# Expert and fc2 weights multiplied on chip, and one product for the routed latents

**Profiler page.** One profiled execution on the slowest core, in us unless ns is written; L12 is line 12 of the kernel. 1 busy time (PEld: TensorE's weight loads), 2 busy tenths in 40 slices (PEclk: granted clock), 3 DMA queues, 4 the chain that ended last, 5 costly groups with the idle time before them and its releaser, 6 DMA issues.

```text
span 146.2 us, 2379 instructions; the slowest of 8 cores (145.7 to 146.2 us)
## 1 busy us (share of the span) xinstructions
PE 139.0 (95%) x810; PEld 114.3 (78%) x810; DVE 108.8 (74%) x209; ACT 105.9 (72%) x258; POOL 84.6 (58%) x84
## 2 busy tenths in 40 slices
PE   7899999999999999999999999999999999999960
PEld 5586865588888888887888888888888787879960
DVE  0524999496944857999898797788888987895433
ACT  4112899793758698899998998899999871877200
POOL 3200999994069496424763636715656683999401
PEclk9999999999999999999999999999999999999999
DMA  4899999996252799990982955929529790000002
GB/s 140 119 392 376 305 343 352 219 184 232 87 195 92 217 276 269 316 361 2 260 305 90 278 220 209 280 89 272 238 87 256 265 374 25 4 0 0 0 0 72
DMA packets 5339, 28.50 MB, mean 195 GB/s; under 512 B 592, under 2 KB 848, under 8 KB 2384
## 3 DMA queue, kind: packets, MB, share of 16 engines
q1 hardware_dynamic: 5328, 28.36, 61.5%
HBM read 28.10 MB, written 0.26 MB: 194 GB/s over the span
## 4 chain that ended last, share of the span: by engine, by line
PE 89%; DVE 7%; ACT 1%; issue 1%; DVEq 0%
PE bank L443 15%; PE bank L448 15%; PE bank L444 15%; PE bank L431 9%; PE bank L702 4%; PE bank L462 3%; PE bank L712 3%; PE bank L688 2%; PE bank L687 2%; PE bank L708 2%; PE bank L691 2%; PE bank L623 2%; PE bank L709 2%; PE bank L519 2%; PE bank L503 2%; PE bank L574 1%
## 5 line engine op out<-in xcount | busy, mean ns | idle before, releaser
L366 POOL TENSOR_TENSOR lo_w<-raw,hi_w 128x512 fp32r<-128x512 f32 (+1 forms) x53 | 70.9, 1360 | 36.2 <-DVE lo_w L1026 26.6
L852 ACT ACTIVATE hi_w<-raw 128x512 fp32r<-128x512 f32 (+1 forms) x84 | 47.2, 638 | 0.0
L1026 DVE TENSOR_TENSOR lo_w<-raw,hi_w 128x512 fp32r<-128x512 f32 x39 | 30.0, 806 | 0.0
L443 PE MATMUL bank<-hi_w,xTh 128*128 128x512 f32 (+1 forms) x52 | 20.9, 404 | 0.2 <-ACT xTh L852 0.2
L444 PE MATMUL bank<-lo_w,xTh 128*128 128x512 f32 (+1 forms) x52 | 19.9, 384 | 0.0
L448 PE MATMUL bank<-hi_w,xTl 128*128 128x512 f32 (+1 forms) x52 | 18.3, 386 | 0.0
L959 ACT ACTIVATE x_p<-bank,x_nb 128x256 f32<-128x256 f32 x32 | 14.8, 475 | 2.3 <-DVE x_nb L1187 2.2
L1187 DVE TENSOR_REDUCE x_nb<-bank 128x2 f32<-128x512 f32 x16 | 11.0, 689 | 6.2 <-PE bank L691 6.1
L443 PE MATMUL bank<-hi_w,OTh 128*128 128x512 f32 (+1 forms) x36 | 13.8, 387 | 0.0
L1026 DVE TENSOR_TENSOR PTl<-bank,PTh 128x512 fp32r<-128x512 f32 x16 | 10.7, 686 | 4.0 <-ACT PTh L852 3.8
L444 PE MATMUL bank<-lo_w,OTh 128*128 128x512 f32 (+1 forms) x36 | 13.1, 370 | 0.0
(11 more groups left out here) (154 smaller groups left out, 295.1 us busy)
## 6 DMA issues: line engine op xcount, KB each, us to landing
raw<-w_q_dram SPq DMA_DIRECT2D x8, 1024.0 KB, 11.6
raw<-w_o_dram SPq DMA_DIRECT2D x8, 1024.0 KB, 9.9
raw<-w_up_dram SPq DMA_DIRECT2D x2, 1024.0 KB, 8.2
raw<-w_dn_dram SPq DMA_DIRECT2D x2, 1024.0 KB, 9.2
raw<-w_sq_dram SPq DMA_DIRECT2D x4, 256.0 KB, 7.3
raw<-w_xk_dram SPq DMA_DIRECT2D x1, 1024.0 KB, 10.1
raw<-w_xv_dram SPq DMA_DIRECT2D x1, 1024.0 KB, 12.7
raw<-w_so_dram SPq DMA_DIRECT2D x1, 1024.0 KB, 15.2
```

The costliest lines, as they stand in the source:

```text
L366: gp.tensor_tensor(lo_w[s][:, tile(c, t)], raw[s][:, tile(c, t)], f32(hi_w[s][:, tile(c, t)]), ALU.subtract).then_inc(g_wlo, 1)
L443: pe.matmul(dst, l, hi_w[s][:, cols], start=start and n == 0, stop=False)
L852: return act.activation(dst, src, ACT.Copy, scale=scale)
L1026: return dve.tensor_tensor(dst, src, f32(hi_part), ALU.subtract)
```

**Old kernel.**

| what | us |
|---|---|
| time, median of 3 (lowest, highest) | 148.36 (148.29, 148.48) |
| span of the profiled execution, slowest core | 146.2 |
| spans of the 8 cores | 145.7 to 146.2 |
| PE busy | 139.0 (95%) |
| PE weight load busy | 114.3 (78%) |
| DVE busy | 108.8 (74%) |
| ACT busy | 105.9 (72%) |
| POOL busy | 84.6 (58%) |

**Computes.**

```python
x = x + ffn(_layernorm(x))            # the third normalisation

# ffn(h), with HID, INT, LAT, NE, K = 512, 1024, 256, 8, 2
logits = h @ gate_w                   # 512 x 8
routing_weights, _ = top_k(logits, K)
g = relu(h @ up_w) ** 2               # 512 x 1024
shared_out = g @ down_w               # 1024 x 512
x_latent = h @ fc1_w                  # 512 x 256
expert_out = x_latent @ expert_w      # 256 x 256
moe_out = expert_out * sum(routing_weights)
routed_out = moe_out @ fc2_w          # 256 x 512
return layernorm(shared_out + routed_out) * gamma + beta
```

**Change tried.** The host passes the expert weights transposed. On chip, expert x fc2 (256 x 256 by 256 x 512) is computed in twelve matmuls of 512 columns (`combine`), its two results go to banks 3 and 5, and ScalarE and VectorE write their high and low halves into the unused columns of fc2's slot. The latents are multiplied by the routing sum before they are transposed, and go through the combined weights in one product. fc2 is loaded behind fc and ahead of up0, and the tiles of the last chunks are handed out anew.

```diff
           + [name for u in range(GROUPS - 3) for name in (f"o{u}", f"q{u + 3}")]
-          + [f"o{u}" for u in range(GROUPS - 3, GROUPS)] + ["fc", "up0", "up1", "dn0", "dn1", "f2"])
+          + [f"o{u}" for u in range(GROUPS - 3, GROUPS)] + ["fc", "f2", "up0", "up1", "dn0", "dn1"])
...
-TILES = {c: (0, 1) if c in ("fc", "f2") else (0, 1, 2, 3) for c in SPLIT}
+TILES = {c: {"fc": (0, 1, 2), "f2": (0, 1)}.get(c, (0, 1, 2, 3)) for c in SPLIT}
+EXPERT = slice(KC * FW, KC * FW + LC * LAT)
...
 ACT_STEP += [[tiles("o5", 0), tiles("o5", 1, 2, 3), tiles("o6")],
-             [tiles("o7", 0), tiles("o7", 1, 2, 3), tiles("fc") + tiles("up0", 0, 1)],
-             [tiles("up0", 2), tiles("up0", 3) + tiles("up1", 0), tiles("up1", 1, 2, 3)]]
-
-ACT_LATE = [tiles("dn0", 0, 1), tiles("dn0", 2, 3) + tiles("dn1", 0), tiles("dn1", 1, 2), tiles("dn1", 3), tiles("f2")]
+             [tiles("o7", 0), tiles("o7", 1, 2, 3), [("fc", 2), ("f2", 0), ("f2", 1), ("fc", 0)]],
+             [[("fc", 1)], tiles("up0", 0, 1), tiles("up0", 2, 3) + tiles("up1", 0)]]
...
+ACT_LATE = [tiles("up1", 1, 2), tiles("up1", 3) + tiles("dn0", 0, 1), tiles("dn0", 2, 3), tiles("dn1", 0), tiles("dn1", 1, 2, 3)]
...
-DVE_LATE = [tiles("up1", 2) + tiles("dn0", 1), tiles("dn0", 3), tiles("dn1", 1), tiles("f2", 1)]
+DVE_LATE = [tiles("up1", 2), tiles("dn0", 1), tiles("dn0", 3), tiles("dn1", 1)]
...
 POOL_STEP += [[tiles("o6", 0, 1), tiles("o7", 0, 1)],
-              [tiles("fc") + tiles("up0", 0), tiles("up0", 3) + tiles("up1", 0, 1)]]
-POOL_LATE = tiles("up1", 3) + tiles("dn0", 0, 2) + tiles("dn1", 0, 2, 3) + tiles("f2", 0)
+              [[("fc", 2), ("f2", 0), ("f2", 1)], tiles("fc", 0, 1) + tiles("up0", 0, 3) + tiles("up1", 0)]]
+POOL_LATE = tiles("up1", 1, 3) + tiles("dn0", 0, 2) + tiles("dn1", 0, 2, 3)
...
         def tile(c, t):
+            if (c, t) == ("fc", 2):
+                return EXPERT
             n = WIDTH.get(c, D)
             return slice(t * n, (t + 1) * n)
+
+        def combined(a):
+
+            return slice((LC + a) * D, (LC + a + 1) * D)
...
-            gp.wait_ge(v_moeT, 1)
+            gp.wait_ge(v_hT, 2)
             gp.tensor_tensor(xb[:], x_res, bet[:], ALU.add).then_inc(g_xb, 1)
...
-            def value_products(dst, cols, pair, lo_count):
+            def combine(steps):
+
+                for a, k in steps:
+                    low_rows, low_cols, b = ((0, 0, 0), (0, 1, 0), (0, 0, 1), (0, 1, 1), (1, 0, 0), (1, 0, 1))[k]
+                    if k == 0:
+                        pe.wait_ge(*lo_done("fc", 2))
+                    if k in (0, 2):
+                        pe.wait_ge(*lo_done("f2", b))
+                    first = EXPERT.start + b * LAT + a * P
+                    op = pe.matmul(bank[(3, 5)[a]][:], (hi_w, lo_w)[low_rows][slot("fc")][:, first:first + P],
+                                   (hi_w, lo_w)[low_cols][slot("f2")][:, b * D:(b + 1) * D], start=k == 0, stop=k == 5)
+                    if k == 5:
+                        op.then_inc(pe_eff, 1)
+
+            def value_products(dst, cols, pair, lo_count, between=()):
                 for c in range(2):
                     pe.matmul(dst, Vh[:, c, cols], PTh[:, c, pair], start=c == 0, stop=False)
                     pe.matmul(dst, Vl[:, c, cols], PTh[:, c, pair], start=False, stop=False)
+                combine(between)
                 pe.wait_ge(v_PT, lo_count)
                 for c in range(2):
                     op = pe.matmul(dst, Vh[:, c, cols], PTl[:, c, pair], start=False, stop=c == 1)
...
                 value_products(bank[(6, 1)[p]][:, 0:KEYS], slice((XKV - 1) * XD, XKV * XD), slice(p * KEYS, (p + 1) * KEYS),
-                               2 * GROUPS - 1 + p)
+                               2 * GROUPS - 1 + p, [(0, p)])
...
             last_output(1, (1, 2, 3))
-            warm_up(6, bank[3], mask_r[:])
+            combine([(0, k) for k in range(2, 6)] + [(1, k) for k in range(4)])
 
 
             turn_centred(3, (0, 6))
+            combine([(1, 4), (1, 5)])
             for n in range(2):
                 pe.wait_ge(a_xT, 5 + n)
                 op = weight_product(bank[1][:, 0:FW], chunks_of(xTh)[2 * n:2 * n + 2], chunks_of(xTl)[2 * n:2 * n + 2], "fc",
...
             up(0, (0, 1, 2, 3))
-            pe.wait_ge(a_lat, 1)
-            turn(bank[4], lat, LC, pe_latT)
+            pe.wait_ge(v_moe, 1)
+            turn(bank[4], moe, LC, pe_moeT)
+            pe.wait_ge(v_eff, 1)
             up(1, (0, 1))
             turn_hidden(0)
             up(1, (2, 3))
-            pe.wait_ge(a_latT, 1)
-            direct_product(bank[5][:, 0:LAT], chunks_of(latT, LC), "fc", [KC * FW + m * LAT for m in range(LC)], True, True,
-                           LAT).then_inc(pe_ex, 1)
-
-            pe.wait_ge(v_route, 1)
+
             for side in range(2):
                 down(0, (0, 1), side)
             turn_hidden(1)
-            pe.wait_ge(v_moe, 1)
-            turn(bank[4][:, KEYS:], moe, LC, pe_moeT)
             for side in range(2):
                 down(0, (2, 3), side)
             for side in range(2):
                 down(1, (0, 1, 2, 3), side)
                 if side == 0:
-                    pe.wait_ge(a_moeT, 1)
-                weight_product(half(side), chunks_of(moeTh, LC), chunks_of(moeTl, LC), "f2", firsts(side, range(LC)), False,
-                               True, KEYS, ll_done=None if side else (v_moeT, 1), waited=side == 1).then_inc(pe_y, 1)
+                    pe.wait_ge(v_moeT, 1)
+                    pe.wait_ge(v_eff, 2)
+                weight_product(half(side), chunks_of(moeTh, LC), chunks_of(moeTl, LC), "f2", firsts(side, (LC, LC + 1)), False,
+                               True, KEYS, waited=True).then_inc(pe_y, 1)
...
             weights_hi(ACT_STEP[GROUPS - 1][2])
 
...
+            def combined_hi(a):
+
+                act.wait_ge(pe_eff, a + 1)
+                copy(hi_w[slot("f2")][:, combined(a)], bank[(3, 5)[a]][:]).then_inc(a_eff, 1)
+
+            combined_hi(0)
             centred(3, xTh, (0, 6))
+            combined_hi(1)
             weights_hi(ACT_LATE[0])
-            act.wait_ge(pe_lat, 1)
+            weights_hi(ACT_LATE[1])
             act.wait_ge(g_rstd, 3)
-            copy(lat[:], bank[1][:, 0:LAT], rstd[:]).then_inc(a_lat, 1)
-            weights_hi(ACT_LATE[1])
...
             relu(0)
-            act.wait_ge(pe_latT, 1)
-            copy(latT[:], bank[4][:, 0:LAT].rearrange("p (k n) -> p k n", n=P)).then_inc(a_latT, 1)
+            act.wait_ge(pe_moeT, 1)
+            copy(moeTh[:], bank[4][:, 0:LAT].rearrange("p (k n) -> p k n", n=P)).then_inc(a_moeT, 1)
             weights_hi(ACT_LATE[2])
             hidden(0)
             weights_hi(ACT_LATE[3])
             relu(1)
             weights_hi(ACT_LATE[4])
             hidden(1)
-            act.wait_ge(pe_moeT, 1)
-            copy(moeTh[:], bank[4][:, LAT:2 * LAT].rearrange("p (k n) -> p k n", n=P)).then_inc(a_moeT, 1)
...
 
-            weights_split(DVE_LATE[0])
-
-            dve.wait_ge(a_lat, 1)
+            def combined_lo(a):
+                dve.wait_ge(a_eff, a + 1)
+                lo(lo_w[slot("f2")][:, combined(a)], bank[(3, 5)[a]][:], hi_w[slot("f2")][:, combined(a)]).then_inc(v_eff, 1)
+
+            combined_lo(0)
+            combined_lo(1)
+            dve.wait_ge(pe_lat, 1)
             dve.wait_ge(g_rstd, 3)
             dve.tensor_scalar(logits[:], bank[1][:, LAT:LAT + NE], rstd[:], None, ALU.mult)
             dve.drain()
             dve.max(top8[:], logits[:])
             dve.drain()
-            dve.tensor_tensor(route[:], top8[:, 0:1], top8[:, 1:2], ALU.add).then_inc(v_route, 1)
+            dve.tensor_tensor(route[:], top8[:, 0:1], top8[:, 1:2], ALU.add)
+            dve.drain()
+            dve.tensor_scalar(moe[:], bank[1][:, 0:LAT], rstd[:], route[:], ALU.mult, ALU.mult).then_inc(v_moe, 1)
+            weights_split(DVE_LATE[0])
             weights_split(DVE_LATE[1])
...
             square(0)
             weights_split(DVE_LATE[2])
             hidden_lo(0)
+            dve.wait_ge(a_moeT, 1)
+            lo(moeTl[:], bank[4][:, 0:LAT].rearrange("p (k n) -> p k n", n=P), moeTh[:]).then_inc(v_moeT, 1)
             square(1)
-            dve.wait_ge(pe_ex, 1)
-            dve.wait_ge(v_route, 1)
-            dve.tensor_scalar(moe[:], bank[5][:, 0:LAT], route[:], None, ALU.mult).then_inc(v_moe, 1)
+            weights_split(DVE_LATE[3])
             hidden_lo(1)
-            dve.wait_ge(a_moeT, 1)
-            lo(moeTl[:], bank[4][:, LAT:2 * LAT].rearrange("p (k n) -> p k n", n=P), moeTh[:]).then_inc(v_moeT, 1)
-            weights_split(DVE_LATE[3])
...
         "fc": _np.concatenate([rows_of(_np.concatenate([given["L0_ffn_fc1_w"], given["L0_ffn_gate_w"]], axis=1)),
-                              rows_of(given["L0_ffn_expert_w"])], axis=1),
+                              rows_of(given["L0_ffn_expert_w"].T)], axis=1),
```

(7 more changed lines are left out.)

**Effect.** Change in run time: +0.53%.

The changed kernel takes 149.31 us (median; 148.82 to 150.51), the kernel before 148.53 us in the same sessions. The ratio is 1.0053, with a 95% interval of 1.0037 to 1.0069: 0.5% or about 0.8 us slower. (Single executions of either program are disturbed and much longer; the ratios leave them out, and a ratio is not exactly the quotient of the two medians beside it.)

What follows compares the result with a forecast made beforehand. The prediction took TensorE to bound this stage: 0.7 to 1.0 us leaves its queue, 0.2 us sticks out, and GpSimd's weight preparation lets only about 0.4 us through. Sum: 148.36 less about 0.45 is 147.9 us, between 147.3 and 148.6.

Steps and rivals of the forecast that it cites:

- The removed expert product and the latents' transposes save 0.7 to 1.0 us of TensorE.: TensorE, behind the normalisation: the full-precision expert product (0.68 us) and two transposes of the latents (at most 0.35 us) leave its queue.
- The twelve added products cost 0.2 us in what sticks out.: TensorE: eight combined-weight products replace the warm-up during normalisation, four go into later waits; 0.2 us allowed for the excess.
- GpSimd's seven tiles end at 137.2, so some 0.4 us of the gain reaches the end.: GpSimd's last list: seven subtractions from about 126 end at 137.2 with dn1's fourth tile, limiting the gain to about 0.4 us.
- A slip of VectorE's first square is hidden in the same 0.4 us.: VectorE's first square of the hidden activations may come later; the 0.4 us limit on the gain was said to cover this.
- The strongest way to slower: VectorE's two tiles run long beside GpSimd, the square comes 0.8 us late.: Ahead of the first square: VectorE's subtractions run long, GpSimd ends 1 us later than reckoned, giving 148.9 us; slower had chance 0.18.

**Why the prediction was wrong.**

It forecast 147.9 us, faster by 0.3%; the time was 149.31 where the kernel before took 148.53, slower by 0.5% (ratio 1.0053, 1.0037 to 1.0069). Durations below are read in the traces, one profiled execution of each kernel; where one kernel reaches a point earlier than another, both are counted from the same event ahead of the first added product. **The main cause:** two subtractions of raw weight tiles, which VectorE now makes between the routing and the first square of the hidden activations, meet GpSimd's subtractions and take 2.95 us instead of 1.28. TensorE idles 0.95 us for the square. With one added wait that kept GpSimd idle meanwhile, and no work moved, the pair took 1.28 us, the idle time vanished, TensorE reached the square's transposes 0.92 us earlier, and the ratio was 1.0009 (0.9981 to 1.0036).

- *The removed expert product and the latents' transposes save 0.7 to 1.0 us of TensorE.* Right in size. From the transposes of the first square to those of the second the changed kernel needs 3.61 us where it needed 4.16 us, and 0.15 of the 3.61 is a wait, so 0.70 us of work left this stage; 0.16 us more left behind it, where the transposes of the routed latents had stood (134.84 to 135.41 before, 135.86 to 136.27 after).
- *The twelve added products cost 0.2 us in what sticks out.* Right in size (0.25 us at the transposes of the centred activations), wrong in reason. VectorE's subtraction of the mean took 0.88 us instead of 0.62 because GpSimd was now subtracting tiles beside it; with GpSimd idle there, it took 0.62 us and the transposes started 0.25 us earlier, as before the change, although the eight products still stood ahead of them. The Trainium skill, SBUF — State Buffer, section "Who interferes with whom", states that `tensor_scalar` can, with suitable operands, enter a mode that takes the port pair VectorE shares with GpSimd; 0.62 against 0.88 us agrees.
- *GpSimd's seven tiles end at 137.2, so some 0.4 us of the gain reaches the end.* Here the sum first failed. It let the tiles follow each other from 126, as if GpSimd were short of time. (Its own two rates, four at 1.62 us and three at 1.37, give 136.6; 137.2 needs 1.6 us for each.) In fact GpSimd began at 126.7, its seven tiles took only 9.5 us, but between them it waited three times for ScalarE's copies (0.39, 1.47 and 0.70 us). These stand behind the first relu, behind the copy of the transposed first square and behind the second relu, and so behind TensorE. It ended at 138.8 (138.4 when both traces are set to the same start). With ScalarE's copies of two tiles of dn1 moved ahead of the second relu its last four tiles ran in 5.54 us without a break, and TensorE reached its last two matmuls 0.45 us earlier (ratio 1.0036, 1.0022 to 1.0050).
- *A slip of VectorE's first square is hidden in the same 0.4 us.* This is the step that turned the sign. The two delays do not cover each other, they follow one another: a late square makes TensorE late, that makes the second relu late, that the copies, and that GpSimd's last tile of dn1. The late square cost 0.98 us, and the wait for that tile 0.47 more. With the second of VectorE's two tiles moved behind the square, TensorE reached its last two matmuls 0.57 us earlier, and GpSimd's tile ended 0.57 us earlier as well: it had followed the square. With ScalarE's copies moved alone it was 0.45 us. With both edits it was 1.09, about the sum, and the kernel was level with the one before (ratio 0.9992, 0.9976 to 1.0008).
- *The strongest way to slower: VectorE's two tiles run long beside GpSimd, the square comes 0.8 us late.* That is what happened. It was priced at 148.9 us, 0.5 above the kernel before, where 0.8 was measured, and it had the smallest chance, 0.18 for slower. The trace of the kernel before had the cost: the same pair took 2.87 us there. But there it began at 125.28, and the routing behind it had to wait until 126.86 for ScalarE's copy of the latents, so 1.6 us of it ran in a wait. The change put the combined halves (1.28 us) in that place and the pair behind.

One reading of our own fell on the way: that the added low halves of the combined weights delay the square. With one of them made much later (0.6 us less ahead of the square) the square came no earlier and the ratio was 1.0050 against 1.0063 for the unaltered change, with overlapping intervals: VectorE waited for the latents instead.

Why both orders mended give only 0.12 us less in the trace than the kernel before, although TensorE has 0.86 us less to do behind the normalisation, can be read there too. 0.25 us are still lost at the normalisation, 0.05 up to the first square, and 0.50 between the transposes of the two squares, where TensorE waits 0.4 us for the low half of the hidden activations; together 0.80 of the 0.86. Not shown: whether the change can be made faster than the kernel before. The pause of GpSimd, which gives the first of these back, was not tried together with the two orders.

**What to carry to other kernels.**

Cost the work of a helper engine from the event that releases its consumer, not over the whole stage: work placed in a wait is free, the same work behind the awaited result is paid in full. Where two helpers subtract from SBUF at the same time, take the duration measured side by side (here up to twice that of one alone) and look at which consumer stands right behind it. And before two delays are counted as one, ask whether the second waits for the first; here TensorE, ScalarE and GpSimd waited for each other in a ring, and the delays added up.

**What the runs showed of the hardware.**

A subtraction of 512 columns on VectorE with both inputs in SBUF took 0.68 us alone and mostly 0.96 to 1.5 us while GpSimd subtracted tiles (one, at 129.24 us in the kernel before, took 0.68 us even there): 2.95 us a pair, and 1.28 us once GpSimd was kept idle. With one input in PSUM the same operation took 0.68 us even in the middle of GpSimd's tiles (at 137.28 us in the variant with one combined half made later, where GpSimd subtracted from 135.62 to 138.30). GpSimd's own tiles took 1.3 us while VectorE subtracted no raw tile and up to 1.6 otherwise (four in 6.47 us, in the kernel before), so both engines waited, VectorE the longer in proportion. The Trainium skill, SBUF — State Buffer, section "SBUF: two separate sides", calls the shared pair of ports "an exclusive lock, not a bandwidth split"; these times agree. The subtraction of the mean (one input, 256 columns, scalar operand) went from 0.62 to 0.88 us for two in the same way.
